# A spectral and patch-frequency convolution block: column tile innermost in xs, regrouped projection, contiguous host arrays

## The diff under test

The halves and xs now hold rows, then the 8 columns of a tile, then the 17 column tiles innermost. A load of xs thus copies whole rows, one run for each partition, where it was one run for each tile; a window of 1x1 weights has its 128 elements 17 elements apart, where they were adjacent. The halves are made in bands of rows (12, 24 of 32) instead of bands of column tiles. The bands of x1 are ordered 0, 2, 1, 3 on the partitions. o_sb has its free dimension cut in four instead of two, so that a projection step takes 32 rows of the turned operand and writes 64 output partitions: 16 products a step in four steps, where it was 4 products a step in eight. The last projection step of the first image comes ahead of the second image's 1x1 convolution, which starts on other PSUM banks. On the host, x by rows, x and the output are stored so that each DMA reads or writes one contiguous piece, and six small loads become one.

```diff
 HL = 4
 HQ = H // HL
+GROUP = (0, 2, 1, 3)
+SW = 4
...
 PW_BANK = (2, 3, 1, 0)
+PW_NEXT_BANK = (6, 4, 2, 3)
 V_BANK = (1, 2, 3, 4, 5, 6, 0, 7)
-PJ_BANK = ((1, 0), (7, 5))
+TURN_OUT_BANK = (6, 4)
+PJ_BANK = (1, 0, 7, 5, 2, 3)
...
-XH_SPLIT, XL_SPLIT = 6, 12
+XH_ROWS, XL_ROWS = 12, 24
...
+FILL_W = [int(n) for n in np.cumsum([0, 2 * C, 1, NCH])]
...
-SMALL_W = [int(n) for n in np.cumsum([0, C16, C16, 2 * P, 1])]
+SMALL_W = [int(n) for n in np.cumsum([0, C16, C16, P, 1])]
...
         turning.close()
-        tq = sb(early, "tq", [2 * TAPS, 2 * C])
-        tapscale_sb = sb(early, "tapscale_sb", [2 * TAPS, 8])
-        wf = sb(early, "wf", [3 * C, NCH])
+        fill_sb = sb(early, "fill_sb", [2 * TAPS, FILL_W[-1] + 7])
...
         xk = sb(ctx, "xk", [P, GC, RB, TILES])
-        xs = sb(ctx, "xs", [3 * C, TILES, XR, PS], F16)
+        xs = sb(ctx, "xs", [3 * C, XR, PS, TILES], F16)
         x1 = [sb(ctx, f"x1_{i}", [P, PIX]) for i in range(B)]
 
 
         halves = ExitStack()
-        xl = sb(halves, "xl", [P, TILES, HQ, PS], F16)
+        xl = sb(halves, "xl", [P, HQ, PS, TILES], F16)
         sb(halves, "gap3", [P, 8 * BANK - TILES * HQ * PS // 2])
-        xh = sb(halves, "xh", [P, TILES, HQ, PS], F16)
+        xh = sb(halves, "xh", [P, HQ, PS, TILES], F16)
         halves.close()
 
...
 
 
-        o_sb = sb(ctx, "o_sb", [P, 2, C16, NP // 2])
-        rows_early = [o_sb[:, 0, 8 * h:8 * h + 8].rearrange("p q (l c) -> p q l c", l=HL) for h in range(2)]
+        o_sb = sb(ctx, "o_sb", [P, SW, C16, NP // SW])
+        rows_early = [o_sb[:, 2 * h // SW:2 * h // SW + 1].rearrange("p a c n -> p (a c n)").rearrange(
+            "p (q l c) -> p q l c", l=HL, c=C) for h in (0, 2)]
 
         both_tmp = sb(ctx, "both_tmp", [P, 2 * BANK])
         tmp = [both_tmp[:, i * BANK:(i + 1) * BANK] for i in range(2)]
+        turned = [tmp[0], tmp[1], qks[:, 5], qks[:, 6]]
         deviation = [both_tmp[:, :], qks[:, 5:7].rearrange("p a n -> p (a n)")]
         acc = tmp[0]
...
-        NSMALL = 6
+        NSMALL = 1
         BD_ACT, BD_DVE = (2, 2), (6, 2)
 
         block = ctx.enter_context(nc.Block())
 
         def by_half(a):
 
-            return a.rearrange("p (c s n) -> p c s n", c=2, s=2)
+            return a.rearrange("p (c s n) -> p c s n", c=2, s=SW)
 
         def over_channels(a):
 
-            return a.rearrange("p (s n) -> p s n", s=2).unsqueeze(2).broadcast_to([P, 2, 4, NP // 2])
-
-        def x_split(t, i):
-
-            src = x1[i][:, :].rearrange("p (r w) -> p r w", w=W)
-            n, h = PS - PAD, XH_SPLIT
-            return ([(t[:, 0, :, PAD:PS], src[:, :, 0:n])] +
-                    [(t[:, a:z, :, :].rearrange("p t r c -> p r t c"),
-                      src[:, :, PS * a - PAD:PS * z - PAD].rearrange("p r (t c) -> p r t c", c=PS))
-                     for a, z in ((1, h), (h, XL_SPLIT), (XL_SPLIT, PB))] +
-                    [(t[:, PB, :, 0:PAD], src[:, :, W - PAD:W])])
+            return a.rearrange("p (s n) -> p s n", s=SW).unsqueeze(2).broadcast_to([P, SW, 4, NP // SW])
+
+        def x_split(t, i, a, z):
+
+            src = x1[i][:, :].rearrange("p (r t c) -> p r c t", t=PB, c=PS)[:, a:z]
+            n = PS - PAD
+            return [(t[:, a:z, PAD:PS, 0:PB], src[:, :, 0:n]), (t[:, a:z, 0:PAD, 1:TILES], src[:, :, n:PS])]
+
+        def pw_bank(d, r):
+
+            return bank[(PW_NEXT_BANK if d else PW_BANK)[r % 4]]
+
+        def pj_bank(m, k):
+
+            return bank[PJ_BANK[(SW * m + k) % len(PJ_BANK)]]
 
         def mix_bank(n, half, qp):
 
...
 
         def sp_x(sp, i):
 
             for h in range(X_HALVES):
                 part = slice(PIX // X_HALVES * h, PIX // X_HALVES * (h + 1))
-                sp.dma_start(x1[i][:, part], x[i][:, part]).then_inc(x1_in[i][h], 16)
+                sp.dma_start(x1[i][:, part], x[i, h]).then_inc(x1_in[i][h], 16)
 
         def sp_spectra_chunk(sp, n):
 
...
             def load(s, src, a, z, hl):
-                sp.dma_start(xs[s * C:(s + 1) * C, a:z, PAD + hl * HQ:PAD + (hl + 1) * HQ, :],
-                             src[hl * C:(hl + 1) * C, a:z, :, :]).then_inc(xs_in[hl], 16)
+                sp.dma_start(xs[s * C:(s + 1) * C, PAD + hl * HQ + a:PAD + hl * HQ + z],
+                             src[GROUP[hl] * C:(GROUP[hl] + 1) * C, a:z]).then_inc(xs_in[hl], 16)
 
             first, n = HL // 2, b * 2 + 2 * d
             sp.wait_ge(xh_made, n + 1)
             for hl in range(first):
-                load(0, xh, 0, XH_SPLIT, hl)
+                load(0, xh, 0, XH_ROWS, hl)
             sp.wait_ge(xh_made, n + 2)
             for hl in range(first):
-                load(0, xh, XH_SPLIT, TILES, hl)
-                load(2, xh, 0, TILES, hl)
+                load(0, xh, XH_ROWS, HQ, hl)
+                load(2, xh, 0, HQ, hl)
             sp.wait_ge(xl_made, b + d + 1)
             if b + d > 0:
                 sp.wait_ge(xl_made_pool, b + d)
             sp.wait_ge(pads_zero, n + 2)
             for hl in range(first):
-                load(1, xl, 0, TILES, hl)
+                load(1, xl, 0, HQ, hl)
             for hl in range(first, HL):
                 for s, src in ((0, xh), (2, xh), (1, xl)):
-                    load(s, src, 0, TILES, hl)
+                    load(s, src, 0, HQ, hl)
 
         def sp_body(sp, b, last):
...
                 part = slice(PIX // OUT_PARTS * q, PIX // OUT_PARTS * (q + 1))
-                sp.dma_start(out[b][:, part], x1[b][:, part]).then_inc(out_done, 16)
+                sp.dma_start(out[b, q], x1[b][:, part]).then_inc(out_done, 16)
             if last:
...
 
             sp.wait_ge(s1_turned, 2 * B)
-            for part in range(2):
-                sp.dma_start(tq[TAPS * part:TAPS * part + TAPS, :], taps_qk).then_inc(small_in, 16)
-            sp.dma_start(tapscale_sb[:, 0:1], tapscale).then_inc(small_in, 16)
-            for part in range(3):
-                sp.dma_start(wf[part * C:(part + 1) * C, :], w1x1).then_inc(small_in, 16)
+            sp.dma_start(fill_sb[:, 0:FILL_W[-1]], fill_w).then_inc(small_in, 16)
             sp.wait_ge(s1_sqsum, B)
             load_weights(sp, CHUNKS - 1)
 
...
                     pool.wait_ge(inv_filled, (n - 2) * UNITS + last_unit + 1)
-                nc.gpsimd.memset(t[:, 0, :, 0:PAD], 0.0)
-                nc.gpsimd.memset(t[:, PB, :, PAD:PS], 0.0).then_inc(pads_zero, 1)
+                nc.gpsimd.memset(t[:, :, 0:PAD, 0], 0.0)
+                nc.gpsimd.memset(t[:, :, PAD:PS, PB], 0.0).then_inc(pads_zero, 1)
 
 
         def pool_xl(pool, i):
@@ -606,7 +612,7 @@
             pool.wait_ge(mu_filled, i)
             pool.wait_ge(normal, 2 * i + 2)
             pool.wait_ge(xh_made, 2 * i + 2)
-            for (dst, src), (hi, _) in list(zip(x_split(xl, i), x_split(xh, i)))[3:]:
+            for (dst, src), (hi, _) in zip(x_split(xl, i, XL_ROWS, HQ), x_split(xh, i, XL_ROWS, HQ)):
                 last = nc.gpsimd.tensor_tensor(dst, src, hi, ALU.subtract)
...
 
-            nc.gpsimd.memset(xs[:, :, 0:PAD, :], 0.0).then_inc(xs_zero, 1)
-            nc.gpsimd.memset(xs[:, :, PAD + H:XR, :], 0.0).then_inc(xs_zero, 1)
+            nc.gpsimd.memset(xs[:, 0:PAD], 0.0).then_inc(xs_zero, 1)
...
             elif d and r >= 2:
-                pe.wait_ge(pj_added, b * 8 + 7)
+                pe.wait_ge(pj_added, b * 8 + 6)
+            elif d:
+                pe.wait_ge(zt_out, b * 8 + 8)
             for k, w in enumerate(range(PER * r, min(PER * r + PER, WIN))):
                 rb, p = divmod(w, TILES)
-                last = nc.tensor.matmul(bank[PW_BANK[r % 4]][:, k * GC:(k + 1) * GC],
-                                        xs[:, p, PS * rb:PS * rb + WR, :].rearrange("k r c -> k (r c)"),
+                last = nc.tensor.matmul(pw_bank(d, r)[:, k * GC:(k + 1) * GC],
+                                        xs[:, PS * rb:PS * rb + WR, :, p].rearrange("k r c -> k (r c)"),
                                         w16[:, g * GC:(g + 1) * GC], start=True, stop=True)
             last.then_inc(pw_filled, 1)
 
@@ -779,7 +787,7 @@
                     g, ch = channels[e]
                     last = nc.tensor.matmul(bank[to][64 * e:64 * e + 64, i * NP:(i + 1) * NP],
                                             T[:, g * GC + ch, t, :],
-                                            xk[:, ch, :, t:t + PB].rearrange("p r (s x) -> p s r x", s=2),
+                                            xk[:, ch, :, t:t + PB].rearrange("p r (s x) -> p s r x", s=SW),
                                             start=(t == 0), stop=(t == 1))
             return last
...
@@ -854,32 +862,37 @@
                                             deviation[k % 2][:, at:at + NP], start=(k + h == 0), stop=(k + h == 4))
             last.then_inc(sq_used, 1)
 
-        def pe_turn(b, jc):
+        def pe_turn(b, n):
+
 
             pe = nc.tensor
-            if jc == 0:
+            if n == 0:
                 pe.wait_ge(gated, b * 8 + 8)
-            if jc >= 2:
```

(172 more changed lines are left out.)

## The computation

```python
def _L0_conv_ref(x, w1_re, w1_im, w2_re, w2_im):      # 32 input and output channels, 32 x 32 modes
    x_ft = jnp.fft.rfft2(x, axes=(-2, -1))
    top = jnp.einsum('bixy,ioxy->boxy', x_ft[:, :, :M1, :M2], w1)
    bot = jnp.einsum('bixy,ioxy->boxy', x_ft[:, :, -M1:, :M2], w2)
    ...
    return jnp.fft.irfft2(out_ft, s=(H, W), axes=(-2, -1)).astype(jnp.float32)

def _L1_conv_ref(x, q_w, q_dw, kv_w, kv_dw, ln_w, ln_b, proj_w, proj_b):
    q = conv2d(conv2d(x, q_w, 0), q_dw, 1, groups=c)            # 1x1, then 3x3 by channel
    kv = conv2d(conv2d(x, kv_w, 0), kv_dw, 3, groups=2 * c)     # 1x1, then 7x7 by channel
    k, v = (kv[:, :c], kv[:, c:])
    of = jnp.fft.fft2(patchify(q, 8)) * jnp.fft.fft2(patchify(k, 8))
    out = unpatchify(jnp.fft.ifft2(of).real)
    ...                                                          # layer norm over channels, ln_w, ln_b
    out = out * v
    return conv2d(out, proj_w, 0) + proj_b[None, :, None, None]

x = x + _L0_conv_ref(_gn(x), ...)      # x: 16 x 32 x 128 x 128, float32
x = x + _L1_conv_ref(_gn(x), ...)      # _gn: normalization of each channel over its 128 x 128 pixels
```

## Baseline

| what | value |
|---|---|
| time, median of 3 runs | 344.75 us |
| time of the profiled execution's span, slowest core | 336.4 us |
| spans of the eight cores | 329.4 to 336.4 us |
| PE busy | 287.9 us (86%) |
| PE weight loads busy | 208.3 us (62%) |
| VectorE busy | 165.8 us (49%) |
| ScalarE busy | 177.1 us (53%) |
| chain that ended last: PE, DMA, ScalarE, SP's queue | 60%, 14%, 9%, 7% |
| line 475 (the loads of xs) on that chain, as SP's issue | 4% |
| DMA queue of the loads and stores, share of 16 engines | 56.0% |
| packets under 512 B, under 2 KB, of all | 3688, 18152, of 27926 |

### Its profile

One profiled execution on the slowest core, in us unless ns is written; L12 is line 12 of the kernel. 1 busy time (PEld: TensorE's weight loads), 2 busy tenths in 40 slices (PEclk: granted clock), 3 DMA queues, 4 the chain that ended last, 5 costly groups with the idle time before them and its releaser, 6 DMA issues.

```text
span 336.4 us, 8881 instructions; the slowest of 8 cores (329.4 to 336.4 us)
## 1 busy us (share of the span) xinstructions
PE 287.9 (86%) x3882; PEld 208.3 (62%) x3882; DVE 165.8 (49%) x293; ACT 177.1 (53%) x323; POOL 23.8 (7%) x39
## 2 busy tenths in 40 slices
PE   0989859587449698799999997999999999979995
PEld 0957648366448697665567643676865586535763
DVE  0936404312005667624359259954803465375933
ACT  1457445112135976556677756633846695443541
POOL 4000001113000140000000011000040000000000
PEclk9999979969777899969999999999999999999999
DMA  6999999997799479905540352944045521300014
GB/s 155 273 361 326 323 349 313 328 271 168 216 267 269 159 157 180 295 16 123 122 116 15 86 124 55 193 68 184 9 124 126 127 66 33 96 2 0 2 62 187
DMA packets 27926, 53.37 MB, mean 159 GB/s; under 512 B 3688, under 2 KB 18152, under 8 KB 24808
## 3 DMA queue, kind: packets, MB, share of 16 engines
q1 hardware_dynamic: 27056, 52.26, 56.0%
q10 hardware_dynamic: 576, 0.30, 0.4%
q0 software_dynamic: 256, 0.26, 0.3%
HBM read 32.49 MB, written 5.24 MB: 112 GB/s over the span
## 4 chain that ended last, share of the span: by engine, by line
PE 60%; DMA 14%; ACT 9%; SPq 7%; DVE 5%; issue 4%; POOL 0%; ACTq 0%; DVEq 0%; POOLq 0%
PE bank L780 25%; DMA Wm<-in_mix_w 7%; PE bank L770 6%; PE bank L879 5%; PE bank L681 4%; SPq L475 4%; PE bank L841 3%; PE bank L739 3%; PE bank L866 3%; DMA xs<-xl 2%; PE bank L694 2%; PE bank L722 2%; ACT xk L1135 2%; DMA xt<-in_x_by_row 2%; PE bank L957 1%
## 5 line engine op out<-in xcount | busy, mean ns | idle before, releaser
L780 PE MATMUL bank<-xk,T 128*64 128x256 f32 x768 | 96.4, 404 | 1.7 <-ACT xk L1135 1.7
L780 PEld LDWEIGHTS bank<-xk,T 128*64 128x64 f32 x768 | 57.5, 138 | 41.1 <-issue 11.7
L1171 ACT ACTIVATE qks<-bank 64x512 f32<-64x512 f32 x64 | 37.9, 592 | 31.8 <-PE bank L780 31.4
L1441 DVE TENSOR_TENSOR qks<-qks 128x512 f32<-128x512 f32 x32 | 20.5, 688 | 43.7 <-DMA qks<-qks 43.7
L770 PE MATMUL bank<-w,xs 96*128 96x48 f16 x1088 | 33.6, 184 | 4.0 <-issue 1.1
L770 PEld LDWEIGHTS bank<-w,xs 96*128 96x128 f16 x1088 | 31.0, 96 | 8.7 <-issue 3.4
L1433 DVE COPY xk<-bank 128x480 f32<-128x480 f32 (+1 forms) x52 | 30.1, 623 | 11.5 <-PE bank L770 11.0
L1135 ACT ACTIVATE xk<-bank 128x480 f32<-128x480 f32 x60 | 32.1, 574 | 5.5 <-PE bank L770 4.6
L957 PE MATMUL bank<-Wm,bd 128*32 128x128 f32 x512 | 18.9, 296 | 8.2 <-issue 4.3
L681 PE MATMUL bank<-fh_sb,xt 128*128 128x128 f32 x128 | 17.1, 300 | 8.4 <-DMA xt<-in_x_by_row 8.0
L1376 DVE SCALAR_TENSOR_TENSOR x<-bank,x 128x512 f32<-128x512 f32 x16 | 11.1, 692 | 24.9 <-PE bank L739 24.6
(11 more groups left out here) (110 smaller groups left out, 361.1 us busy)
## 6 DMA issues: line engine op xcount, KB each, us to landing
Wm<-in_mix_w SPq DMA_DIRECT2D x16, 1024.0 KB, 27.7
xt<-in_x_by_row SPq DMA_DIRECT2D x8, 512.0 KB, 12.3
x<-in_x SPq DMA_DIRECT2D x4, 1024.0 KB, 15.6
qks<-qks SPq DMA_DIRECT2D x64, 64.0 KB, 2.0
qks<-qks SPq DMA_DIRECT2D x32, 128.0 KB, 2.3
out_y<-x SPq DMA_DIRECT2D x8, 512.0 KB, 2.6
xs<-xh SPq DMA_DIRECT2D x12, 272.0 KB, 6.6
basis<-in_basis SPq DMA_DIRECT2D x4, 784.0 KB
```

What stands on the lines that cost most here:

```text
L780: last = nc.tensor.matmul(bank[to][64 * e:64 * e + 64, i * NP:(i + 1) * NP], T[:, g * GC + ch, t, :], xk[:, ch, :, t:t + PB].rearrange("p ...
L1171: last = nc.scalar.activation(dst[e][u % RING][64 * e:64 * e + 64], bank[4 + ty][64 * e:64 * e + 64, :], ACT.Copy)
L1441: last = nc.vector.tensor_tensor(KS[e][u % RING], QQ[e][u % RING], KS[e][u % RING], ALU.mult)
```

## Measured

The kernel now needs 14.6% more time.

The kernel after the change takes 391.83 us (median of four runs, 391.21 to 392.25) against 344.19 us (339.77 to 345.25) for the kernel before on the same chips: 1.146 times as long, with a 95% interval of 1.139 to 1.154. The profiled execution spans 390.4 us on its slowest core, against 336.4 us.

A forecast was written before the change was run, and what follows sets the result against it. The prediction took TensorE to bound the kernel nearly everywhere the change acts. From 344.75 us it subtracted 2.3 (xs loads), 7.4 (projection) and 0.7 (host layout, small load), with the weight-load rate kept, giving 334.3 us, range 326 to 360.

The forecast's parts named there:

- I take the rate as kept in the likeliest case: 1x1 convolution: 128-column weight loads keep following each other about 30 ns apart despite the stride, so it adds no time.
- The rival's price: 1x1 products: strided load moves one column per cycle, 53 ns instead of 30, adding 25 us, about 359 us; over a quarter.
- the term for them: First image's 1x1 convolution: longer runs into xs shorten waiting for its pieces, at most 2.6 us gained, 2.3 counted.
- The projection term: Projection: 16 products take the time of four, halving 9.1 us an image; with the last image's additions, 7.4 us gained.
- the prediction's terms for these parts: Projection and last image's ending, 7.4 us gained; host layout and the single small load, 0.7 us gained.

## Afterwards

### Why the prediction was wrong

The prediction gave 334 us (326 to 360) and faster as the likeliest outcome; measured were 391.83 us, 47.6 us more than before. The 1x1 convolution takes its weights from xs, a tensor that DMA fills from two float16 halves of the image, xh and xl; its results go to xk, which the filter products read.

**The main cause is the stride of the 1x1 weights.** Each of the 1088 products of the 1x1 convolution loads 128 float16 weights that lie 17 elements (34 bytes) apart after the change. With one line changed so that the same number of products take adjacent elements of the same tensor (wrong ones, so the run counts for its time alone), the kernel ran in 351.5 us instead of 391.83: 40.3 of the 47.6 us. The busy time of the products went from 68.6 us back to 34.1 us (33.6 before the change).

**The failed step: "I take the rate as kept in the likeliest case".** The prediction saw that the trace showed 182 ns for a strided 32-column load against 118 ns for a nearly contiguous one, and set it aside because those loads were spread over four column groups and cost 26 ns each in busy time. It said that the trace did not tell what 128 columns cost, and still put the stride at nothing in the likeliest case. In the 1x1 stage, where each load carries 128 columns, strided loads lasted 172 ns instead of 96, and a product came every 62 ns instead of every 30. That it was the spreading over four column groups that kept the price out of the earlier group's busy time is argued; no run spread or gathered those loads.

**The rival's price was too small as well.** As the strongest way to a slower kernel the prediction named a strided load that moves one column per TensorE cycle: 53 ns for a product and 25 us in all. That the load's stride sets the pace was right; the size and the tie to the clock were not. The products cost 35 us more (68.6 - 33.6), and 67 to 69 products passed in 4 us both at a granted clock of 1.00 and at 0.50. What counts is the distance between neighbouring weights, up to a point: in runs that changed only the line that picks them, weights 2 elements apart cost 33.6 us for all products, 4 apart 37.8 us, 8 apart 68.0 us, 17 apart 68.6 us. The Trainium skill states in "SBUF — State Buffer", section "Specifications (TRN2)", that SBUF has 16-byte lines and that at least two hits in a line are needed for full bandwidth. The traces agree in the main: with steps of 4 and 8 bytes, so four and two weights to a line, loads lasted 97 and 115 ns; with 16 and 34 bytes, one to a line, 163 and 172 ns. They differ in one point: at two weights to a line the pace was not quite full, with 37.8 us for the products against 34.1 with adjacent weights. The Trainium skill also has, in "TensorE: Matmul & The Clock Gate", section "Weight-path perf modes — Fast Weight Load (FWL) and DoubleRow", a range of steps of up to 1,024 elements in which the fast load of 128 weights is allowed; that a step is allowed did not make it fast here, as the 62 ns show. Which kind of load the kernel used is not shown by any run.

**No term for the clock.** In the slow 1x1 stages TensorE issued a product every 62 ns without idling, and on the core shown the granted clock fell from 1.00 to 0.50 in three of the four (the first stage already began at 0.54). The products themselves did not slow down, but the filters behind them, which start at the low clock, did: 110.0 us instead of the 102.3 us that the same filters took with adjacent weights. That is 7.7 us on the core shown and 6.9 in the mean of the eight. The two runs differ in the one line that sets the stride, so it belongs to the stride too.

**No term for making the halves.** The prediction spoke only of the loads that carry xh and xl into xs, and put the making of xh and xl at nothing. Writing the column tile innermost makes ScalarE and VectorE read the float32 image 32 bytes apart. 960 elements took ScalarE 1.95 us, where the kernel before made 1536 in 1.52 us. On the first image ScalarE's longer work on xh delays its copies of the transformed rows, TensorE stands idle for 6.5 us ahead of the inverse-transform columns, where it did not idle before the change, and the 1x1 convolution opens at 137.3 instead of 129.8 us. On the second image ScalarE's xh (8.1 us) holds back the copies that the layer norm waits for. The size is shown by two runs without strided weights: 351.5 us with the new halves and adjacent weights, and 339.98 us with the old layout of xh, xl and xs, 11.5 us. Of these, 7.4 us in the mean of the eight cores are there when the first 1x1 stage opens (at 131.7 to 139.1 us against 124.8 to 130.1). That the reads' stride is the reason for the slow pieces is argued, not isolated: it is the only non-adjacent innermost access in them. Reading in pixel order and writing 17 elements apart instead was no way out: 960 elements then took ScalarE 4.7 us, and the kernel with adjacent weights 383.93 us.

**The loads got shorter, but the term for them was too large.** The prediction counted 2.3 us for longer runs into xs, because it took all of TensorE's idle time in the first 1x1 stage for waiting on loads. The trace of the kernel before puts 0.51 us of it down to a piece of xs, 1.09 us to no wait that it shows, and 0.63 us behind the last product to a copy by ScalarE (start us, us, what, then idle time before it):

```profile
139.60 1.77 PE L770 MATMUL bank<-w,xs 96*128 96x48 f16 x57 [0.51 <-DMA xs<-xl]
142.46 1.58 PE L770 MATMUL bank<-w,xs 96*128 96x48 f16 x35 [1.09 <-issue]
144.67 1.94 PE L780 MATMUL bank<-xk,T 128*64 128x256 f32 x7 [0.63 <-ACT xk L1135]
```

Packets fell from 27926 to 15511, and nearly all of that came from the halves (27671 with their old layout and the rest of the change kept). The loads of xh landed in 4.9 us instead of 6.6, and the waits for xs left the chain. But they also left it on seven of eight cores with the old layout of the halves, so the longer runs were not needed for that, and after the change the stage opened later and became bound by its weight loads.

**The projection term was nearly right; its side effect was missed.** The prediction halved the projection's 9.1 us an image, since sixteen small products should take the time of four. They did: the projection's products cost 9.0 us instead of 17.9 for both images. With the old layout of the halves, the turn and projection of the first image together with the 1x1 stage behind them took 19.8 us instead of 22.5, and those of the last image 11.5 us instead of 14.4: 5.7 us on the cores shown, where 7.4 were predicted. But with the old layout of the halves, and the new projection, the contiguous host arrays and the single small load kept, the whole kernel took 0.9906 of the time before (0.9843 to 0.9968), about 3 us, where the prediction's terms for these parts made 8.1 us. The cut of o_sb (the tensor that is turned and projected) in four that the projection needs makes the filters read xk in pieces of 4 columns instead of 8, and 768 filter records cost 101.8 us instead of 96.4, which takes 5.4 us back. That the clock is not the reason is read from the two traces at full clock (3.76 against 3.98 us for 32 records); that the pieces are is argued, and was not run by itself. What the host layout brings alone was not tried.

### What to carry to other kernels

Before making DMA runs longer by moving an index innermost, list every engine that reads or writes the tensor afterwards and price its innermost step: here 12,400 fewer packets removed at most 1.1 us of recorded waiting on any core, while 1088 products with strided weights cost 35 us more. For float16 weights a step of up to 8 bytes (4 elements) was almost free, and 16 bytes and more doubled the time of a product; other types were not tried. If an existing strided group in the trace takes longer for each instruction but looks cheap in busy time, ask what overlaps it before taking the busy time as its price.

### What the runs showed of the hardware that had not been expected

A strided weight load costs the same time at both clock levels (67 to 69 products in 4 us at 1.00 and at 0.50), so it is bound by something other than TensorE's clock.

There is no price for distance beyond 16 bytes: 68.0 us at 16 bytes and 68.6 us at 34.

Float16 writes 34 bytes apart in runs of 3 or 5 elements cost ScalarE 4.7 us for 960 elements, against 1.9 us for float32 reads 32 bytes apart with adjacent writes; VectorE's subtraction took 4.6 us and 1.9 us for the same pieces.
